# Storing every key mask by DMA, reordering the front, and moving the first burst and the max steps one unit sooner

## The edit

The two VectorE copies that write the masks of the odd half of `KS` are gone. Four DMAs write them instead, in the rows that the stacks don't overwrite, so the masks are eight DMAs in place of four. On SP the masks of the even half now all go ahead of the other stores, the parts of the initial keys are stored before the parts of block 0's queries and keys, and the masks of the odd half are issued around the first stack load. A max step waits for all eight.

On GpSimd the first `rstd` is computed ahead of the last mask step, and the low part of the query and key weights (and all behind it) waits until VectorE has normalised both blocks. On ScalarE the high parts of the second weight chunk come after the router. On VectorE the first routing step follows at once on the third parts, ahead of unit 0, and each of the other five comes one unit sooner. The first burst is at unit 17 in place of 18, the max steps start at units 7 and 20 in place of 8 and 21, the max rows are at 15 and 29 in place of 16 and 30, and the values of block 1 at 18 and 19 in place of 19 and 20.

```diff
@@ -64,7 +64,7 @@
-    ATT_AT = {18: 0, 33: 1}
+    ATT_AT = {17: 0, 33: 1}
     PARTS_AT = 7
     COMBINE_AT = 6
@@ -116,9 +116,9 @@
-    V_AT = {3: (0, 0), 4: (0, 1), 19: (1, 0), 20: (1, 1)}
-    ROWS_AT = {8: [("c", 0)], 16: [("m", 0)], 30: [("m", 1)]}
-    MAX_FROM = {8: 0, 21: 1}
+    V_AT = {3: (0, 0), 4: (0, 1), 18: (1, 0), 19: (1, 1)}
+    ROWS_AT = {8: [("c", 0)], 15: [("m", 0)], 29: [("m", 1)]}
+    MAX_FROM = {7: 0, 20: 1}
     MAX_STEP = 2
     MAX_AT = {n + i: (b, MAX_STEP * i, MAX_STEP * (i + 1))
@@ -246,8 +246,7 @@
         s_qfill = sem("query_stack_filled")
         s_rowq = sem("query_row_steps")
-        s_kmask = sem("odd_key_masks_stored")
-        s_kmd = sem("even_key_masks_stored")
+        s_kmd = sem("key_masks_stored")
         s_kiz = sem("key_init_cleared")
         s_qkh = sem("qk_weights_high")
@@ -299,7 +298,7 @@
         NSTK = (3, 4)
-        KEY_FILLS = 2
+        KEY_FILLS = 8
         NPST = sum(len(rows) for rows in Q_ROWS + K_ROWS)
         HALF = HG * DH // 2
@@ -413,11 +412,11 @@
                 return t.rearrange("(h d) r t -> (d r) h t", d=DH)
-            def fill_even_masks(h0, h1):
+            def fill_masks(odd, h0, h1):
                 for rows in (slice(1, ODD_END, 2), slice(ODD_END, P)):
                     n = len(range(rows.start, rows.stop, rows.step or 1))
-                    sp.dma_start(KS[rows, 0, h0:h1, :, :].rearrange("p h s r -> p (h s) r"),
+                    sp.dma_start(KS[rows, odd, h0:h1, :, :].rearrange("p h s r -> p (h s) r"),
                                  maskb[rows, :].rearrange("p (a r) -> p a r", a=1)
                                  .broadcast_to([n, (h1 - h0) * SEQ, L])).then_inc(s_kmd, 16)
@@ -460,20 +459,21 @@
             sp.wait_ge(s_mask, 6)
-            fill_even_masks(0, H // 2)
-            store_parts(0)
-            fill_even_masks(H // 2, H)
+            fill_masks(0, 0, H // 2)
+            fill_masks(0, H // 2, H)
             sp.wait_ge(s_ki, 4)
             for a in range(NPART):
                 store_rows(ki_dram, kip, a, K_ROWS[a], s_kid)
-
-            sp.wait_ge(s_kmask, KEY_FILLS)
+            store_parts(0)
+            fill_masks(1, 0, H // 2)
+
             sp.wait_ge(s_qfill, 2)
             sp.wait_ge(s_pst[0], 16 * NPST)
             sp.wait_ge(s_kid, 16 * len(sum(K_ROWS, ())))
-            for s in range(SEQ):
-                load_stacks(0, s)
+            load_stacks(0, 0)
+            fill_masks(1, H // 2, H)
+            load_stacks(0, 1)
             store_parts(1)
@@ -575,14 +575,16 @@
             pool.wait_ge(s_mask, 5)
+            pool.wait_ge(s_const, 1)
+            pool.wait_ge(s_rowq, 3)
+            front_rstd(0)
+            pool.wait_ge(s_rstd, 1)
             pool.affine_select(out=maskb[top_rows, :], in_=maskb[top_rows, :], compare_op=ALU.is_ge, fill=1.0,
                                base=M_ROW - ODD_END - 1, pattern=[[0, L]], channel_multiplier=-1).then_inc(s_mask, 1)
-            pool.wait_ge(s_const, 1)
-            pool.wait_ge(s_rowq, 3)
             pool.wait_ge(s_mask, 6)
-            front_rstd(0)
             front_rstd(1)
+            pool.wait_ge(s_xn[1], 1)
             pool.wait_ge(s_qkh, 1)
             pool.tensor_tensor(qk_lo[:, :], WF[:, 0:2 * P], qk_hi[:, :].bitcast(f32), ALU.subtract).then_inc(s_qkl, 1)
@@ -690,7 +692,7 @@
                     pe.wait_ge(s_stk[b][s], 16 * NSTK[b])
                     pe.wait_ge(s_kis[s], 16)
-                    pe.wait_ge(s_kmd, 64)
+                    pe.wait_ge(s_kmd, 16 * KEY_FILLS)
                 for i in range(HG):
                     h = hg * HG + i
@@ -1035,10 +1037,10 @@
             front_part1(0, 0)
             front_part1(0, 1)
-            weights_high(1)
             front_part2(0, 0)
             front_part2(0, 1)
             front_router()
+            weights_high(1)
             highs = []
             for n in range(UNITS):
@@ -1091,13 +1093,6 @@
                               .broadcast_to([P, (h1 - h0) * NT * 2, WIN])).then_inc(s_qfill, 1)
-            def fill_odd_masks(h0, h1):
-
-                dve.wait_ge(s_mask, 6)
-                v.tensor_copy(KS[:, 1, h0:h1, :, :].rearrange("p h s r -> p (h s) r"),
-                              maskb[:, :].rearrange("p (a r) -> p a r", a=1)
-                              .broadcast_to([P, (h1 - h0) * SEQ, L])).then_inc(s_kmask, 1)
-
             def front_part3(i):
@@ -1283,13 +1278,12 @@
             front_low(0)
             front_low(1)
-            fill_odd_masks(0, H // 2)
             front_rest(0, 0)
             front_rest(0, 1)
-            fill_odd_masks(H // 2, H)
             front_part3(0)
             front_part3(1)
-            routing = (route_scores, route_groups, route_top_groups, route_group_mask, route_experts, route_weights)
+            route_scores()
+            routing = (route_groups, route_top_groups, route_group_mask, route_experts, route_weights)
             for n in range(UNITS):
                 for use in beside[n]:
```

## The computation

```python
xn = layernorm(x)                                  # x: 32 sequences of 256 tokens, 128 wide
# windowed attention, 16 heads of 8, window 64
q, k, v = xn @ Wq.T, xn @ Wk.T, xn @ Wv.T
k_pad, v_pad = concat(last_k, k), concat(last_v, v)        # 63 initial rows ahead of each sequence
scores = einsum('blhd,blwhd->blwh', q, k_pad[:, idx]) * dh ** -0.5
attn = einsum('blwh,blwhd->blhd', softmax(scores, axis=2), v_pad[:, idx]) @ Wo.T
# 32 routed experts (8 of them per token, from 4 of 8 groups) of 64 hidden columns, and a shared one of 128
combine = ...                                      # top-k weights of sigmoid(xn @ gate_w.T) + bias
routed = einsum('tei,ehi->th', silu(g) * u * combine[:, :, None], w_down)
shared = (silu(xn @ sh_gate.T) * (xn @ sh_up.T)) @ sh_down.T
out = x + attn + routed + shared
```

## Where the time went without the edit

| | before |
|---|---|
| median of 3 runs (lowest to highest) | 159.03 us (158.34 to 159.44) |
| time of the profiled execution | 159.35 us |
| span of the slowest core in it, core 4 | 157.4 us |
| spans of the 8 cores | 149.9 to 157.4 us |
| busy on core 4: PE, DVE, ACT, POOL | 139.0, 113.2, 91.2, 78.7 us |
| PE busy in 24 to 32, 32 to 40, 40 to 48 us of core 4 | 7.29, 4.25, 6.45 us |
| granted TensorE clock in the same three stretches | 1.00, 1.00, 0.79 |
| mean of the middle matmul of a gate or up product (L631), core 4 | 0.401 us |
| a normalising operation of DVE (L1123), core 4: shortest, median, longest | 0.335, 0.343, 1.300 us |
| DVE's two copies of the odd mask halves (L1097), core 4 | 1.22 and 2.30 us |

### Its profile

How to read it: one execution, slowest core, us unless ns; L and a number is a source line. 1 busy time by engine, 2 the same in 40 slices (tenths; PEclk the granted TensorE clock), 3 DMA queues, 4 the chain that set the end, 5 groups by cost and what they waited for, 6 DMA issues and landing times. The chain is left out here.

```text
span 157.4 us, 3850 instructions; the slowest of 8 cores (149.9 to 157.4 us)
## 1 busy us (share of the span) xinstructions
PE 139.0 (88%) x1490; PEld 100.6 (64%) x1490; DVE 113.2 (72%) x260; ACT 91.2 (58%) x167; POOL 78.7 (50%) x88
## 2 busy tenths in 40 slices
PE   6849999883499999897999999999999899889981
PEld 6748886652466666565557776677767577567750
DVE  5895898995369888756438994768697737537993
ACT  7635789738036364459848874424543548878830
POOL 7890593058225655368654630833382364546620
PEclk9985899999789999999999999999999999999999
DMA  5990897088999330021003737400100000000003
GB/s 147 213 225 5 191 329 173 8 186 196 230 283 310 132 100 4 0 52 63 4 7 104 179 106 165 114 0 2 48 6 0 0 13 4 0 6 4 0 4 133
DMA packets 20848, 14.75 MB, mean 94 GB/s; under 512 B 6751, under 2 KB 18910, under 8 KB 20830
## 3 DMA queue, kind: packets, MB, share of 16 engines
q1 hardware_dynamic: 19822, 11.95, 28.8%
q10 hardware_dynamic: 1008, 2.56, 6.3%
HBM read 9.27 MB, written 3.77 MB: 83 GB/s over the span
## 5 line engine op out<-in xcount | busy, mean ns | idle before, releaser
L540 POOL TENSOR_TENSOR HL<-HID,HH 128x512 fp32r<-128x512 f32 x34 | 43.7, 1285 | 50.0 <-ACT HH L1015 50.0
L1007 ACT ACTIVATE SG<-pR 128x512 f32<-128x512 f32 x34 | 20.2, 596 | 40.1 <-PE pR L632 40.0
L1229 DVE TENSOR_TENSOR HID<-pR,SG 128x512 f32<-128x512 f32 x34 | 23.4, 690 | 16.0 <-issue 9.6
L630 PE MATMUL pR<-xh,gu_hi 128*128 128x512 f32 x68 | 32.7, 481 | 2.2 <-DVE HID L1229 2.2
L1239 DVE TENSOR_TENSOR HID<-HID,pC 128x512 f32<-128x512 f32 x32 | 21.8, 681 | 9.5 <-PE pC L735 9.5
L632 PE MATMUL pR<-xh,gu_lo 128*128 128x512 f32 x68 | 27.3, 401 | 0.0
L631 PE MATMUL pR<-xl,gu_hi 128*128 128x512 f32 x68 | 27.2, 401 | 0.0
L1208 DVE TENSOR_REDUCE NM<-pF 128x4 f32<-128x512 f32 x32 | 20.6, 684 | 6.5 <-PE pF L698 6.5
L1015 ACT ACTIVATE HH<-HID 128x512 fp32r<-128x512 f32 x34 | 21.5, 633 | 2.3 <-DVE HID L1239 1.0
L1023 ACT ACTIVATE PT<-pF 128x512 f32<-128x512 f32 x32 | 17.4, 596 | 7.4 <-PE pF L792 7.4
L502 POOL TENSOR_TENSOR gu_lo<-w_raw,gu_hi 128x512 fp32r<-128x512 f32 (+1 forms) x9 | 11.0, 1219 | 17.4 <-ACT gu_hi L913 17.4
(11 more groups left out here) (140 smaller groups left out, 205.7 us busy)
## 6 DMA issues: line engine op xcount, KB each, us to landing
w_raw<-w_experts ACTq DMA_DIRECT2D x6, 384.0 KB, 4.0
QS<-q_dram SPq DMA_DIRECT2D x4, 384.0 KB, 6.8
KS<-k_dram SPq DMA_DIRECT2D x4, 384.0 KB, 7.6
KS<-k_dram SPq DMA_DIRECT2D x4, 288.0 KB, 7.6
k_dram<-KP SPq DMA_DIRECT2D x4, 256.0 KB, 4.5
w_raw<-w_experts SPq DMA_DIRECT2D x2, 384.0 KB, 6.2
KS<-maskb SPq DMA_DIRECT2D x2, 384.0 KB, 5.1
q_dram<-QP SPq DMA_DIRECT2D x2, 384.0 KB, 4.5
```

Of the source, the lines that this page charges most:

```text
L540: pool.tensor_tensor(HL[:, n % HH_SLOTS, :], HID[:, n % HID_SLOTS, :], HH[:, n % HH_SLOTS, :].bitcast(f32), ALU.subtract).then_inc(s_hl, 1)
L630: nc.tensor.matmul(dst, hi, m_hi, start=start, stop=False)
L1007: nc.scalar.activation(silu_at(n), gate_bank(n)[:, :], ACT.Silu).then_inc(s_sg, 1)
L1229: v.tensor_tensor(HID[:, n % HID_SLOTS, :], up_bank(n)[:, :], silu_at(n), ALU.mult).then_inc(s_h1, 1)
```

## Expected

Where the change acts, the slowest core's limit was the wait for the first block's stacks, not TensorE. Gains of 1.5 us net there, 0.5 to 1 us of clock and about 1 us from the front made roughly 3 us: 156.0 us, range 152.5 to 159.3.

## On the chip

Run time went up by 3.3%.

The changed kernel took 164.50 us (median of 4 runs, 163.88 to 164.94) against 159.03 us before (median of 4 runs, 158.34 to 159.44): a ratio of 1.0328, with a 95% interval of 1.0266 to 1.0390. It is slower by 5.5 us. The eight cores span 159.3 to 162.7 us; before, they spanned 149.9 to 157.4 us.

A forecast was written before the change was run, and what follows sets the result against it.

The forecast's parts named there:

- The step that failed: Block 0's first max step: wait one unit earlier, stacks and masks complete near 37.5 us instead of 41.4; net gain 1.5 us.
- The unit: At the first max step, the wait comes one unit earlier, with a unit of about 2.5 us still to do.
- The landing: First block's stacks and masks: issued at about 25 us, complete 12 to 13 us later, near 37.5 us instead of 41.4.
- the added bytes: 1,280 KB more by DMA, half ahead of the first max step's last condition; about 11.5 us becomes 12 to 13 us.
- The clock: TensorE's granted clock, lowered right after the first max step's wait on the slowest core: gain of 0.5 to 1 us.
- the 1 us that the prediction gave the front: Front of the kernel, VectorE copies removed and normalisation sooner: a gain of about 1 us.
- The eight normalising operations: VectorE's normalisation beside GpSimd: 3.95 us before, about 3 us with GpSimd held back, starting some 0.7 us sooner.
- The way in which the time could end on the other side: Added masks queue ahead of the stacks' landing; every core waits 4 us or more at low clock; about 161 us.
- Slower by over 1%: Outcome class for the whole kernel's time: chance 0.14, against 0.64 for faster by over 1% and 0.22 within 1%.
- Core 6, the fastest: Sign from the before trace: core 6 did not meet the stack wait and ended 7.5 us sooner, clock 0.998.

## Review

### Why the prediction was wrong

**The main cause.** The changed kernel is slower because block 0's first max step is asked for beside unit 7 instead of unit 8, while its operands land no sooner than TensorE needs them for unit 8. In the kernel before, the last DMA of the first stacks landed 0.09 us ahead of that step on each of the eight cores, the fastest included; in the changed kernel with its tables put back, the step for unit 8 still waited 1.4 to 4.4 us. TensorE works in program order, so that step blocks unit 7's up product, unit 8's gate and the combine rows, which before ran ahead of the wait. In the kernel before, that entry alone (`MAX_FROM` 8 to 7) raised the time from 158.74 to 165.23 us, a ratio of 1.0402. In the changed kernel, going back to unit 8 for block 0's max steps, with the max rows at 16, gave 160.18 us in place of 164.50 us.

**What each part is worth.** Measured medians, with the kernel before at 159.0 to 159.2 us beside them:

| odd masks, with the new front order | tables of before | tables as changed |
|---|---|---|
| copied by VectorE | 156.87 us | 161.41 us |
| stored by DMA | 158.83 us | 164.50 us |

The front's order brings 2.3 us by the medians, 1.8 us by the ratio. From there the tables cost 4.5 us, the DMA masks 2.0 us, and the two together 1.1 us more than their sum: 156.87 + 4.5 + 2.0 + 1.1 = 164.5 us.

**The step that failed.** The prediction saw the wait come one unit earlier, charged one unit of 2.5 us for it, and set it against a landing 3.9 us sooner, for a net gain of 1.5 us (the two figures give 1.4). The cost of the unit was mis-sized, and so was the landing of the last operand.

- *The unit.* It was charged as 2.5 us and costs 4.5 us by the tables alone with VectorE's masks, and 6.5 us in the kernel before. With only that entry changed, core 4 can be set beside core 4 of the kernel before. Until unit 10's max steps (53.51 us against 47.16 us) it falls 6.35 us behind. Its wait begins 4.6 us sooner (33.7 us against 38.2 us, the start of the first max step less the idle time before it) and ends 1.4 us sooner (39.96 against 41.37 us), so the wait itself is 3.2 us longer. From there until unit 8's max steps are done it needs 7.1 us (39.96 to 47.08 us) for two products, the combine rows, four max steps and a wait, where the kernel before, with those products done, needs 1.0 us. From there to unit 10's max steps it takes 6.4 us against 4.8 us. Sum: -1.4 + 6.1 + 1.6 = 6.3 us. It has then done one pair of max steps more, and at the end of the span it is 6.1 us behind. Inside are a new wait of 1.2 us, since the second half of unit 8's max steps needs the bank that the combine rows hold until ScalarE has copied them, and the low clock: matmuls start 0.43 us apart in place of 0.23 us, and the granted clock from 42 to 52 us is 0.50 against 0.88 on core 4 before. Before, ScalarE copied the combine rows during the wait, and the clock was back at 44.2 us. A wait moved ahead of independent work costs that work, and all that the wait itself used to hide.
- *The landing.* The prediction had stacks and masks complete near 37.5 us, 12 to 13 us behind the first stack issue. The issue was right: it was said to be at about 25 us and came at 24.39 us. The stacks were right too: on the slowest core, core 2, their last DMA landed at 37.3 us. But the last operand landed at 40.7 us, 16.3 us behind the issue, and the step started at 40.84 us there, at 37.9 to 41.3 us on the eight. What was late were the masks of heads 8 to 15 in the odd half. With these waited for two steps later, the first step started at 34.3 to 37.1 us and the kernel took 161.12 us. All 1,280 KB that were added had to land before that step, not half of them. The two DMAs of the last 640 KB were issued behind the stacks, in stretches whose DMA share was 0.86 and then 1.17 on that core, and the last landed 2.9 to 4.9 us after the stacks on the eight cores. The prediction gave the added bytes 0.5 to 1.5 us, as if they were spread over the stacks, where what counts is the landing of the last one.
- *The clock.* It was to give back 0.5 to 1 us, for which the prediction shows no working. It took more instead: the granted clock from 42 to 52 us was 0.67 on core 2 after the change and 0.88 on core 4 before.

**What held.** The stacks were issued and landed about when forecast, 5.5 and 4.0 us sooner than on the slowest core before. The front's order alone, with the sooner stacks in it, brought 1.8 to 2.3 us; the 1 us that the prediction gave the front beside the sooner stacks was not measured by itself. The eight normalising operations were to take about 3 us: on core 2 they ran from 6.64 us, and the last started at 9.0 us.

The way in which the time could end on the other side was named rightly in its main part: every core waits 4 us or more at the low clock, at about 161 us. All eight cores wait, for 5.3 to 8.4 us, and the time is 164.5 us, beyond that figure and beyond the range, which ended at 159.3 us. The masks that ended the wait did not queue ahead of the stacks, though, but landed behind them. Slower by over 1% was given a chance of 0.14, although the trace of before had its sign. Core 6, the fastest, was read as a core that did not meet the wait. It started its first max step at 34.30 us, with no idle time that the profile lists, but its stacks had landed only at 34.20 us. A core that only just doesn't wait has no unit to give.

### What to carry to other kernels

An engine that works in program order should meet a late operand as late as its work allows: before moving its consumer a step ahead, find when the last of the operands lands, on every core, and what independent work would then stand behind the wait. When a wait has several conditions, time the last to land, and let each consumer wait only for what it reads; here the split wait alone brought 3.4 us. A change made of several parts can hide a gain: the front's order, worth about 2 us, was lost under the table entry and the late masks.

### What the runs showed of the hardware that was not expected

**On one core the low clock lasted.** Behind its first wait, core 4 of the kernel before had its products back at 0.40 us within about 3 us. In the same kernel with the max steps from unit 7, matmuls stayed at 0.63 us from 40.96 us until 52.6 us. Its granted clock was 0.50 from 42 to 52 us, the lower of the two levels (1.2 and 2.4 GHz), with TensorE busy for 8.79 of the 10 us. What came ahead was an idle time of 6.30 us there and of 3.13 us in the kernel before, and a second one of 1.21 us followed. The length of the first wait does not order the cores: on the seven others of the same execution, behind waits of 4.9 to 8.0 us and second ones of 1.2 to 1.8 us, the granted clock from 42 to 52 us was 0.71 to 1.00, and it was 0.93 on core 6, which had waited longest (8.00 us). What kept core 4 low is open. The Trainium skill's page "TensorE: Matmul & The Clock Gate", in the section "Wait — 56ns, not 53.3ns?", gives a start-to-start of 426.7 ns for 512 columns at 1.2 GHz and 215.7 ns at 2.4 GHz. The trace agrees on the first (42.83 to 43.26 us), and shows 0.23 us in place of the second (52.96 to 53.19 us), which is the figure that counts here.

**VectorE's normalisation stalled beside GpSimd, on some cores.** A normalising operation has a median of 0.34 us everywhere. The longest took 1.30 to 1.36 us on five cores of the kernel before (1, 3, 4, 5, 7), and 0.76 us on the other three. In the changed kernel, where GpSimd's next work is held until both blocks are normalised, the longest took 0.53 us on every core. The line on core 2 after the change (shortest, median, longest ns):

```profile
L1118 DVE TENSOR_SCALAR X<-X,mv,rstd x8: 333/341/534, 6.6 to 9.0; 128x128 f32<-128x128 f32 x8
```

The Trainium skill's page "SBUF — State Buffer", in the section "SBUF: two separate sides", says that VectorE and GpSimd share a port pair, which goes as an exclusive lock for a whole instruction to a GpSimd operation or to a VectorE operation that needs it (one in a 2-port mode, for example), whichever starts first. The trace agrees in time and size: on core 4 before, the normalising operation that took 1.30 us started at 8.85 us, beside a subtraction of GpSimd's that started at 8.80 us and took 1.25 us. On core 2 before, the same subtraction came only at 9.81 us, and the longest normalising operation took 0.76 us. That this port was the cause was not tried by itself.
